# A ring of 32 tiles for the neighbour sums, and row buffers for twelve edge groups

**Trace summary.** One profiled execution on the slowest core, in us unless ns is written; L12 is line 12 of the kernel. 1 busy time (PEld: TensorE's weight loads), 2 busy tenths in 40 slices (PEclk: granted clock), 3 DMA queues, 4 the chain that ended last, 5 costly groups with the idle time before them and its releaser, 6 DMA issues.

```text
span 3462.1 us, 40481 instructions
## 1 busy us (share of the span) xinstructions
PE 2376.4 (69%) x12708; PEld 1711.1 (49%) x12708; DVE 1766.9 (51%) x4468; ACT 1034.2 (30%) x2247; POOL 2102.4 (61%) x1981
## 2 busy tenths in 40 slices
PE   0167777665565756676666656564666999999998
PEld 0033333332344544454544333342444888888887
DVE  7455555554244545454543333333337666666665
ACT  2111121110133323233322222121223444544444
POOL 2456666666666666666666666666653565565553
PEclk9889988887777788787877677776767999999999
DMA  7544444443344444444444434343433322323321
GB/s 249 182 117 133 132 129 131 128 120 108 112 134 134 135 133 132 134 137 129 139 133 116 122 112 121 114 119 116 117 103 93 57 52 51 52 62 70 65 35 13
DMA packets 270413, 386.94 MB, mean 112 GB/s; under 512 B 51528, under 2 KB 209998, under 8 KB 270096
## 3 DMA queue, kind: packets, MB, share of 16 engines
q0 software_dynamic: 105984, 245.21, 27.7%
q1 hardware_dynamic: 123346, 100.70, 9.6%
q10 hardware_dynamic: 40870, 38.41, 3.3%
HBM read 321.97 MB, written 67.21 MB: 112 GB/s over the span
## 4 chain that ended last, share of the span: by engine, by line
PE 33%; issue 22%; DVE 15%; another core or an unknown queue 15%; ACT 6%; POOL 5%; DMA 2%; DVEq 2%; ACTq 0%; POOLq 0%; SPq 0%
PE bank L619 8%; POOL rows_sb L542 5%; PE bank L775 4%; PE bank L777 4%; PE bank L776 4%; PE bank L649 3%; DVEq L963 2%; PE bank L701 1%; PE bank L628 1%; PE bank L704 1%; DVE rows_sb L1223 1%; DVE arena L980 1%; DVE rows_sb L1215 1%; PE bank L706 1%
## 5 line engine op out<-in xcount | busy, mean ns | idle before, releaser
L542 POOL DMA_INDIRECT rows_sb<-xn_scratch,src_sb x1664 | 1618.3, 973 | 928.7 <-issue 556.4
L619 PE MATMUL bank<-rows_sb,s_sb 128*48 128x256 f32 x3328 | 579.1, 445 | 277.0 <-issue 245.5
L619 PEld LDWEIGHTS bank<-rows_sb,s_sb 128*48 128x48 f32 x3328 | 249.4, 140 | 529.6 <-issue 439.8
L965 DVE TENSOR_TENSOR acc<-acc,bank 128x96 f32 x416 | 106.0, 255 | 675.7 <-remote 252.1
L580 POOL DMA_INDIRECT out_dram<-rows_sb,sca_i x128 | 222.3, 1737 | 309.0 <-DVE rows_sb L1228 281.8
L1321 ACT ACT_TABLE_LOAD x95 | 121.9, 1283 | 769.6 <-remote 694.0
L775 PE MATMUL bank<-w_lo,hid 128*128 128x256 f32 (+1 forms) x1024 | 292.1, 285 | 0.0
L777 PE MATMUL bank<-w_hi,hid 128*128 128x256 f32 (+1 forms) x1024 | 289.4, 283 | 0.0
L776 PE MATMUL bank<-w_hi,hid 128*128 128x256 f32 (+1 forms) x1024 | 289.4, 283 | 0.0
L1293 ACT COPY sums<-bank 112x256 f32<-112x256 f32 x208 | 77.0, 372 | 624.4 <-remote 497.7
L628 PE MATMUL bank<-ident,sums 112*128 112x112 f32 x416 | 103.0, 324 | 233.4 <-DVE acc L965 121.0
(11 more groups left out here) (186 smaller groups left out, 4740.4 us busy)
## 6 DMA issues: line engine op xcount, KB each, us to landing
rows_sb<-xn_scratch,src_sb POOLq DMA_INDIRECT x1664
arena<-xn_scratch SPq DMA_DIRECT2D x194, 128.0 KB
w_raw<-ffn_w_in SPq DMA_DIRECT2D x16, 1024.0 KB, 6.5
xnt_scratch<-arena SPq DMA_DIRECT2D x97, 128.0 KB
arena<-xnt_scratch SPq DMA_DIRECT2D x97, 128.0 KB
arena<-x_in SPq DMA_DIRECT2D x97, 128.0 KB
h_scratch<-arena ACTq DMA_DIRECT2D x97, 128.0 KB
out_dram<-arena ACTq DMA_DIRECT2D x97, 128.0 KB
```

What stands on the lines that cost most here:

```text
L542: pool.indirect_dma_start(out=rows_sb[:, c % ROW_SLOTS, :], out_offset=None, in_=xn_d, in_offset=bass.IndirectOffsetOnAxis(ap=src_sb[:, c: ...
L619: m = pe.matmul(psum[p % 2][i * HALF:i * HALF + WIN, 0:D], s_sb[:, p % S_SLOTS, i * GROUP + j, :], rows_sb[:, c % ROW_SLOTS, :], start=j = ...
L965: dve.tensor_tensor(win, win, psum[7][:, 0:H * P].rearrange("p (h w) -> p h w", h=H)[:, :, g % 2 * HALF:g % 2 * HALF + WIN], ALU.add).then ...
```

**Old kernel.**

- time, median of 3 runs: 3458.26 us (3454.35 to 3459.64)
- profiled execution, its own time: 3463.78 us
- its span: 3462.1 us
- granted TensorE clock, mean: 0.836
- busy: PE, DVE, ACT, POOL: 69%, 51%, 30%, 61%
- L542, row gathers on POOL: x1664, 1618.3 us busy, 973 ns each
- L619, pair products on PE: x3328 records, 579.1 us busy
- chain that ended last: PE 33%, issue 22%, DVE 15%, another core or an unknown queue 15%, ACT 6%, POOL 5%
- DMA, first fortieth of the span: 249 GB/s
- DMA over the span: 386.94 MB, mean 112 GB/s

**Computes.**

```python
def gnn(xn, src, dst, w, W1, b1, W2, b2):
    ego = xn @ W1.T + b1
    messages = w[:, None] * xn[src]                      # one row per edge
    neighbor = jax.ops.segment_sum(messages, dst, num_segments=12500)
    side = (neighbor + neighbor * xn) @ W2.T + b2
    out = leaky_relu(ego + side, 0.2)
    return out / max(norm(out), 1e-12)

xn = layernorm(x)
x = x + gnn(xn, src, dst, edge_weight, ...) + mix(xn, ...)   # mix: q/k/v, kv = k^T v / n, gelu MLP
x = x + experts(layernorm(x), ...)                     # top-1 routing into 8 experts
```

**Patch.**

`acc` shrinks from all nodes to a ring of 32 tiles (4096 columns) and a margin of 48. Node tile t lives at column (t mod 32) x 128. When tile t has been read by its "c" step, its columns are refilled for tile t + 32 from `far_scratch` in device memory, by the SP queue, and `add_group` waits for that load. `far_scratch` (128 x 2 x 12,288 floats) is first filled with zeros by one DMA from `weff`, which GpSimd zeroes; it stands on the SP queue behind the weights and ahead of the first loads of the "kv" steps. Group starts are reduced modulo 4096, and at each return of the ring to its start VectorE adds the margin into the first columns. The row buffers hold 12 groups, six pairs, in place of 6: half of them in `rows_sb` and half in a new tensor that is freed before the experts. The branch for far edges runs once per lap; it is left out below.

```diff
--- before.py
+++ after.py
@@ -17,7 +17,8 @@
 HALF = 64
 MARGIN = 96
 STEP = 16
-WIDE = 500
+WIDE = 512
+LAP_TILES = 32
 EPS = 1e-5
 NORM_EPS = 1e-12
 LEAKY = 0.2
@@ -40,13 +41,15 @@
     CAP = max(1, math.ceil(CAPACITY_FACTOR * N / NE))
     SLOT_TILES = -(-CAP // P)
     TABLE = NE * SLOT_TILES
-    WIDE_WINDOWS = -(-N // WIDE)
+    LAP = LAP_TILES * P
+    LAPS = -(-T // LAP_TILES)
+    WIDE_WINDOWS = LAP // WIDE
     GE = 4
     EXPERT_W = H * FF + FC * D
     HID_W = FC * GE * P
     RT = 4
     RB = 7
-    ACC_W = max(WIDE_WINDOWS * WIDE, T * P, N + WIN)
+    ACC_W = LAP + WIN
     HEADS = D // HEADC
     GP, GJ = dst_grouped.shape[0], dst_grouped.shape[1] // (GROUP * P)
     assert GP * GJ == GROUPS == 2 * PAIRS and TABLE <= P and D == 2 * P
@@ -70,6 +73,7 @@
         xn_d = nc.dram_tensor("xn_scratch", [N, D], F32).ap()
         xnt_d = nc.dram_tensor("xnt_scratch", [H, P, T * P], F32).ap()
         h2_d = nc.dram_tensor("h2_scratch", [N, D], F32).ap()
+        far_d = nc.dram_tensor("far_scratch", [P, H, (LAPS - 1) * LAP], F32).ap()
         gmin_d = nc.dram_tensor("group_min_scratch", [GROUPS], I32).ap()
 
 
@@ -87,8 +91,9 @@
         ones = sb("ones", [P, P])
         eps_sb = sb("eps_sb", [P, 1])
         flag_f, flag_i = sb("flag_f", [P, 1]), sb("flag_i", [1, 1], I32)
-        ROW_SLOTS = 6 * GROUP
-        rows_sb = sb("rows_sb", [P, ROW_SLOTS, D])
+        ROW_SLOTS, KEPT_SLOTS = 12 * GROUP, 6 * GROUP
+        rows_sb = sb("rows_sb", [P, KEPT_SLOTS, D])
+        more_rows = before_e.enter_context(nc.sbuf_tensor("more_rows", [P, ROW_SLOTS - KEPT_SLOTS, D], F32, side="right"))
         S_SLOTS, S_GROUPS = 3, 2
         s_sb = sb("s_sb", [P, S_SLOTS, S_GROUPS * GROUP, WIN])
         SUM_SLOTS = 2
...
@@ -245,6 +250,8 @@
             sem("c_squared"), sem("c_comb"), sem("c_h2"), sem("c_turned"), sem("c_copied"), sem("c_logit"), sem("c_kept"))
         far_rows, far_s, far_sum, far_done = sem("far_rows"), sem("far_s"), sem("far_sum"), sem("far_done")
         far_dve, far_pool = sem("far_dve"), sem("far_pool")
+        far_zeroed, far_lap, far_kept, far_passed = sem("far_zeroed"), sem("far_lap"), sem("far_kept"), sem("far_passed")
+        acc_ld = sems("acc_ld", 4)
         r_iota, r_shifted, r_exp, r_hot, r_sums, r_read = (
             sem("r_iota"), sem("r_shifted"), sem("r_exp"), sem("r_hot"), sem("r_sums"), sem("r_read"))
         t_built, t_mm, t_ready, t_scatter = sem("t_built"), sem("t_mm"), sem("t_ready"), sem("t_scatter")
@@ -253,6 +260,10 @@
         l1_mm, l1_relu, l1_rest, l2_mm = sem("l1_mm"), sem("l1_relu"), sem("l1_rest"), sem("l2_mm")
         y_biased, y_scaled, y_done = sem("y_biased"), sem("y_scaled"), sem("y_done")
 
+
+        def row_slot(c):
+            i = c % ROW_SLOTS
+            return rows_sb[:, i, :] if i < KEPT_SLOTS else more_rows[:, i - KEPT_SLOTS, :]
 
         def halves(w):
             return w.rearrange("(h p) f -> p h f", p=P)
@@ -302,6 +313,12 @@
 
         def usual_start(g):
             return g // STEP * per_step + g % STEP * per_group
+
+        def last_tile(g):
+            return min(T - 1, (usual_start(g) + MARGIN + WIN - 1) // P)
+
+        def lap_column(t):
+            return t % LAP_TILES * P
 
         def groups_before(t):
             return sum(usual_start(g) - MARGIN < (t + 1) * P for g in range(GROUPS))
@@ -449,6 +466,23 @@
                     sp.wait_ge(c_based, t - RS + 1)
                 sp.dma_start(c_rows[0:r, o, 0, :], x[t * P:t * P + r, :]).then_inc(cr_ld[o], 16)
                 sp.dma_start(c_rows[0:r, o, 1, :], xn_d[t * P:t * P + r, :]).then_inc(cr_ld[o], 16)
+
+
+            sp.wait_ge(consts, 10)
+            sp.dma_start(far_d.rearrange("p h (n w) -> p (h n) w", w=2 * D),
+                         weff[:, :, :].rearrange("p h d -> p (h d)").unsqueeze(1).broadcast_to(
+                             [P, H * (LAPS - 1) * LAP // (2 * D), 2 * D])).then_inc(far_zeroed, 16)
+
+            def load_acc(t):
+                k = t - LAP_TILES
+                sp.wait_ge(c_summed, k + 1)
+                if k >= len(acc_ld):
+                    sp.wait_ge(acc_ld[k % len(acc_ld)], 16 * (k // len(acc_ld)))
+                else:
+                    sp.wait_ge(far_zeroed, 16)
+                    sp.wait_ge(far_passed, 1)
+                sp.dma_start(acc[:, :, lap_column(t):lap_column(t) + P], far_d[:, :, k * P:(k + 1) * P]
+                             ).then_inc(acc_ld[k % len(acc_ld)], 16)
 
             for p in range(PAIRS + 1):
                 for kind, k in side[p]:
@@ -464,11 +498,13 @@
                                 sp.dma_start(xnt_d[:, :, t * P:t * P + r].rearrange("h p n -> p h n"),
                                              xnt[:, t % R1, :, 0:r]).then_inc(xnt_st[t % R1], 16)
                     elif kind == "c":
-                        for t, s in of_tick(k, (2, 0)):
+                        for t, s in of_tick(k, (2, 0, 3)):
                             if s == 0:
                                 load_turned(t)
                             elif s == 2:
                                 load_rows(t)
+                            elif t + LAP_TILES < T:
+                                load_acc(t + LAP_TILES)
 
             def load_expert(x_):
                 if x_ >= 1:
@@ -503,6 +539,7 @@
                                pattern=[[-1, P]], channel_multiplier=1).then_inc(consts, 1)
             pool.affine_select(out=upper[:, :], in_=ones[:, :], compare_op=ALU.is_ge, fill=0.0, base=0,
                                pattern=[[1, P]], channel_multiplier=-1).then_inc(consts, 1)
+            pool.memset(weff[:, :, :], 0.0).then_inc(consts, 1)
             pool.iota(starts[:, :].rearrange("p (a b) -> p a b", b=STEP), [[per_step, STEPS], [per_group, STEP]],
                       base=-MARGIN, channel_multiplier=0).then_inc(consts, 1)
             pool.iota(e_desc[:, :], [[-1, NE]], base=NE, channel_multiplier=0,
...
             for g in range(GROUPS):
                 if g >= ROW_SLOTS // GROUP:
                     pool.wait_ge(pair_mm, (g - ROW_SLOTS // GROUP) // 2 + 1)
                 for c in range(g * GROUP, (g + 1) * GROUP):
                     pool.indirect_dma_start(
-                        out=rows_sb[:, c % ROW_SLOTS, :], out_offset=None, in_=xn_d,
+                        out=row_slot(c), out_offset=None, in_=xn_d,
                         in_offset=bass.IndirectOffsetOnAxis(ap=src_sb[:, c:c + 1], axis=0)
                     ).then_inc(row_ld[g % len(row_ld)], 16)
 
@@ -617,7 +660,7 @@
                     for i in range(2):
                         c = (2 * p + i) * GROUP + j
                         m = pe.matmul(psum[p % 2][i * HALF:i * HALF + WIN, 0:D], s_sb[:, p % S_SLOTS, i * GROUP + j, :],
-                                      rows_sb[:, c % ROW_SLOTS, :], start=j == 0, stop=j == GROUP - 1)
+                                      row_slot(c), start=j == 0, stop=j == GROUP - 1)
                 m.then_inc(pair_mm, 1)
 
             def turn_pair(p):
...
@@ -874,7 +919,7 @@
             dve.wait_ge(ld_edges, 48)
             dve.wait_ge(ld_gbc, 16)
             dve.wait_ge(consts, 8)
-            dve.wait_ge(consts, 9)
+            dve.wait_ge(consts, 10)
             first = starts[:, 0:GROUPS]
             link(dve.tensor_single_scalar(first, first, 0, ALU.max))
             link(dve.tensor_tensor(gmin_sb[:, :], gmin_sb[:, :], first, ALU.max))
...
+            dve.sem_inc(far_passed, 1)
+            for lap in range(1, LAPS):
+                link(dve.tensor_scalar(first, gmin_sb[:, :], LAP, LAP, ALU.is_ge, ALU.mult))
+                link(dve.tensor_tensor(gmin_sb[:, :], gmin_sb[:, :], first, ALU.subtract))
+
+            loaded, summed = [LAP_TILES - 1], [0]
 
             def build_s(p):
                 if p >= S_SLOTS:
@@ -960,7 +1019,12 @@
                 dve.wait_ge(pair_turned, g // 2 + 1)
                 if g:
                     dve.wait_ge(grp_added, g)
-                at = dve.value_load(gmin_sb[0:1, g:g + 1], min_val=0, max_val=N - 1)
+                while loaded[0] < last_tile(g):
+                    loaded[0] += 1
+                    k = loaded[0] - LAP_TILES
+                    assert k < summed[0], (g, k, summed[0])
+                    dve.wait_ge(acc_ld[k % len(acc_ld)], 16 * (k // len(acc_ld) + 1))
+                at = dve.value_load(gmin_sb[0:1, g:g + 1], min_val=0, max_val=LAP - 1)
                 win = acc[:, :, bass.ds(at, WIN)]
                 dve.tensor_tensor(win, win, psum[7][:, 0:H * P].rearrange("p (h w) -> p h w", h=H)[:, :, g % 2 * HALF:g % 2 * HALF + WIN],
                                   ALU.add
@@ -1007,6 +1071,7 @@
                     dve.sem_inc(fold_p, 1)
                 else:
                     dve.wait_ge(fold_w, 1)
+                    dve.wait_ge(far_zeroed, 16)
                     for i in range(H):
                         dve.tensor_copy(weff[:, i, :], psum[4 + i][:, 0:D]).then_inc(dve_seq, 1)
                         links[0] += 1
```

(68 more changed lines are left out.)

**Effect.** New time over old: 1.0042, so close to no change.

The changed kernel took 3472.3 us (median of 8; 3469.07 to 3476.04) against 3458.67 us before. The ratio is 1.0042, with a 95% interval of 1.0031 to 1.0053. The forecast was 3350 us, 108 us faster. The measured time lies inside the stated range of 3140 to 3500 us, but on the other side of the time before: slower had been given a chance of 0.23.

What follows compares the result with a forecast made beforehand. The prediction took the edge stage (2456 of 3462 us) to be bound by GpSimd's gathers plus its waits for row slots, 11.7 us a pair instead of 10.0. It summed 3458 - 150 + 40 to about 3350 us, range 3140 to 3500 us.

Steps and rivals of the forecast that it cites:

- slower: Whole kernel: chance 0.23 that the change makes it slower, against 0.67 for faster by over 0.2% and 0.10 for within 0.2%.
- GpSimd's eight gathers take about 10.0 us: Edge stage: eight gathers take GpSimd about 10.0 us; waiting for slots makes it 11.7 us a pair.
- A pure TensorE limit would not give one number twice, so the ring is part of the loop: Edge stage: 1.46 us a gather in both parts despite different side work, taken as a sign that slots help set the pace.
- the term of 150 us: Edge stage: twice as many row slots give back a third to a half of GpSimd's 372 us idle, about 150 us.
- The objection: Edge stage: when GpSimd stands, two pairs of rows should be ready, so TensorE is late; more slots only let GpSimd run ahead.
- The strongest other side: Edge stage: TensorE gets free only when GpSimd pauses, so no slot helps and the zeros remain; about 3495 us, slower's chance 0.23.
- The zeros, priced at 40 us: SP queue before first node loads: 12.6 MB of zeros, about 50 us partly hidden, with reloads and links; 40 us on the path.
- the sum: Whole kernel: 3458 - 150 + 40, about 3350 us, with the expert stage after 2600 us unchanged.

**Why the prediction was wrong.**

**Main cause.** The pace of the edge stage, 208 pairs of edge groups with eight gathers each, is not set by the number of row buffers. TensorE's finished products reach the other engines late while GpSimd issues gathers, and mostly come out when it pauses; GpSimd pauses when its buffers are full. In the kernel before, ScalarE's copy of a pair began 3.4 us (median) after the recorded end of the product, and 0.05 us with half of the gathers left out. Twelve groups of buffers only let it go further before that pause: it ran 5 to 6 pairs ahead and not 2 to 3, at the same 1.46 to 1.48 us a gather, and the other engines had that much more to work off behind the last gather, 30.1 us against 7.6 us. With the buffers put back to six groups and the ring of 32 tiles kept, the kernel took 3442.34 us, 0.9973 (0.9960 to 0.9986) of the kernel before, where the whole change gives 1.0042 (1.0031 to 1.0053). The doubling of the buffers costs about 24 us by these two ratios.

**What held.** GpSimd's eight gathers take about 10.0 us, and it waits for the pair counter for the rest of 11.7 to 11.8 us. (The 0.95 us and the 556.4 us over 1523 gaps from which the prediction worked this out give 10.5; 90 us of the gaps lie before the first gather, and without them it is 10.0.) With half of the gathers the stage ran at 7.7 us a pair, with none after the first twelve groups at 7.3 us, so neither GpSimd's 10.0 us nor the others' 7.3 us is the pace.

**The step that failed.** The prediction took 150 us off for the row buffers, out of 372 us in which GpSimd waited for free ones. It argued: "A pure TensorE limit would not give one number twice, so the ring is part of the loop", the one number being 1.46 us a gather in two parts of the stage. The first half of that is right; the second does not follow. A pace that is one number while the k/v projections are made and while the node outputs are made, whatever the other engines do there, pointed to GpSimd's own period: eight gathers, or sixteen, and one pause. The waits went from 372 us to 376 us, so the term of 150 us measured nothing. The objection was in the prediction itself: when GpSimd stands, two pairs of rows are already there. It should have outweighed the rest. A wait for a full buffer says that the consumer is late, and more buffers help only if the consumer is at other times without rows. The waits of TensorE for the gathers, 26 us in five waits in the kernel before, said that it hardly ever was.

**The strongest other side, as told,** "TensorE is itself held up while gathers stream, so that it gets free only when GpSimd pauses", is what the runs show. A forced pause of 2 us after each pair's gathers, with all twelve groups of buffers free to use, took GpSimd's waits for TensorE from 376 us to 0.3 us and turned them into waits of TensorE for rows, 833 us. Its time of 3495 us was off by 23 us. So the mechanism was named beforehand, but with the smaller chance; that 3472 us lies within the stated range is owed to the range's width and not to the sum.

**The zeros, priced at 40 us.** The prediction added this for filling the scratch with zeros ahead of the first node loads. With one tile zeroed in place of 12.6 MB, the kernel took 1.0027 of the time before, and 1.0042 with all: about 5 us, not resolved by the intervals. They delay the copy of the first turned k/v tile by 20 us (132 to 152 us), but the second is copied at 196 to 198 us either way.

**What was left out of the sum.** The smaller ring is cleared sooner: the clearing of `acc` falls from 21.01 to 7.00 us, and the gathers start at 107.5 instead of 121.9 us. This can account for the 14 us by which the ring with six groups of row buffers beats the kernel before; it was not tried alone. Also left out was the lag at the end. In the two profiled executions an earlier start of the gathers (14.3 us), a longer stretch of them (4.9), a longer drain (22.6) and 1.0 us behind it make up the 14.1 us between the spans.

**Number or bytes.** With rows of half the width and the same number of gathers the pace stayed, 344 gathers in 500 us at 81 GB/s against 339 at 124. It is their number and not their bytes that goes with the late completions. A gather took GpSimd 944 ns with half the bytes and 949 ns with all. That agrees with the Trainium skill, page "DMA: Bandwidth & Descriptors", section "SWDGE vs HWDGE vs iDMA", which says that for GpSimd's DMAs software computes the descriptors, one pair for each DMA operation, before a DMA engine moves bytes.

**Open.** How the gathers delay TensorE's completions is not settled: whether the matmuls themselves run late or only their signals, and whether GpSimd's issue holds them up or the rows and counter writes still under way. In the kernel before, the last rows ahead of a pause land 2.4 to 2.9 us after the start of the last gather, and the increment of the pair counter that ends the pause comes 2.3 to 4.9 us after it (median 2.9). In one pause TensorE's logged increments, at 209.58 to 209.75 us, coincide with landing counts of the last gather, at 209.63 to 209.76 us. In the changed kernel the recorded end of a product and the copy that waits for it lie up to 22 us apart, and recorded ends of matmuls are modelled. How short a pause would do, with the pace between 10.0 and 11.7 us a pair that it would give, was not tried.

**What to carry to other kernels.**

- Deeper buffers between a producer and a consumer help only if the consumer is at times without input. If the producer always waits at the limit and the consumer hardly ever waits for it, more of them add lag at the end and nothing else. Look at both sides' waits first.
- When a period is the same number in parts with different work, look for an engine whose own run plus a short pause makes that number, and test by giving that engine half the work: here this took the stage from 11.8 to 7.7 us a pair.
- Where a long run of indirect gathers is issued by GpSimd, compare the recorded end of a matmul with the start of the instruction that waits for it; a gap that ends shortly after the gathers pause is not that consumer's slowness.

**What the hardware showed that was not expected.**

- Completions of TensorE lag behind a stream of gathers: with GpSimd at rest the copy came 0.04 us after the product's recorded end, with GpSimd gathering on 21.7 us after, for the same instruction at the same time. Over the stage the median was 3.4 us before, and 0.04 us with a forced break after each pair's gathers.
- The pause that lets them out is short. In the changed kernel GpSimd stands mostly 1.6 to 3.7 us once in 8 or 16 gathers, and a forced break of 2.0 us in the gathers once in 8 does the same.
- The number of gathers counts and not their bytes: with the same number of rows of 512 bytes for 1 KB, the same pace at two thirds of the GB/s.
